# Attention and feed-forward layer on one core: dividing by the softmax sums with channels on partitions

## The edit

With channels on partitions a head's sum is one row, and its channels are 16 rows. `V` now has 16 ones beside the 16 channels of each head, so that `pv` gives the sum 16 times. For even quads of heads the channels come first, for odd quads the ones (`own_values`, `V_ODD`); even quads go to the bank `bEV`, odd ones to `bOD` (the two banks that were `bAV` and `bTR`). An octet is an even and an odd quad. ScalarE's `even_out` copies the even quad twice, once with the rows of the sums zeroed (`VE`), once with the rows of the channels zeroed (`DE`). VectorE's `merge` adds the odd quad's halves to them: `ON` holds 128 rows of channels and `DX` 128 rows of sums, the halves of each 32 rows exchanged. It takes the reciprocal of `DX` (256 columns) and exchanges the halves by a shuffle (`DP`). GpSimd multiplies (`normalise`), ScalarE copies the high part (`chan_hi`), GpSimd subtracts (`chan_lo`); for the last octet VectorE does the multiplication and the subtraction. All six turns of a batch are gone from TensorE, with `OT`, `normalise` and `chan_lo` in their old form.

Merges stand in VectorE's steps 13, 17, 21 and so on. `outp` waits chunk by chunk, and begins one step earlier (step 13 of the next batch instead of 14). The row maxima go through plain products of 72 columns (16 used, the rest zeros) with float32 output into the free half of `bEV`. The exponentials have 10 buffers in place of 8. Behind step 64 the order of gate strips, output products and transposes is new. The columns of the value weights and the rows of the output weights are permuted on the host side, where the weights were also arranged before. The warm-up products read a zeroed tile `T1` in place of `V`.

```diff
-R_PTS = 8
+R_PTS = 10
...
-        DENSE += [("outp", 1, b - 2, 1, g, 2)] if b > 1 else []
+        DENSE += [("outp", 1, b - 2, 1, g - 1, 2)] if b > 1 else []
...
-        DENSE += [("outp", 0, b - 1, 0, g + 14, 2)]
-        TURN += [(kind, n, b - 1, g + at) for kind, n, at in (("back", 0, 1), ("back", 1, 3), ("chan", 0, 5), ("back", 2, 9), ("back", 3, 11), ("chan", 1, 13))]
+        DENSE += [("outp", 0, b - 1, 0, g + 13, 2)]
...
+PIECE_STEPS = (2, 3, 6, 10)
...
+def split_at(g):
+    return [b * OCTS + c for b in range(B) for c in range(OCTS) if (b + 1) * PAIRS + PIECE_STEPS[c] == g]
...
+            nc.gpsimd.memset(T1[:, 0, :], 0.0).then_inc(S["v_init"], 1)
             for i in range(2):
-                nc.gpsimd.memset(V[:, i, :, :, :], 0.0).then_inc(S["v_init"], 1)
...
+                for first, at in ((0, D), (V_ODD, 0)):
+                    ones = V[:, i, :, first:first + V_ODD].rearrange("p t (h k) -> p t h k", k=2 * D)[:, :, :, at:at + D]
+                    nc.gpsimd.memset(ones, 1.0).then_inc(S["v_init"], 1)
...
+            def normalise(o):
+                c = o % OCTS
+                pool.wait_ge(S["dp"], o + 1)
+                pool.wait_ge(S["od"], o + 1)
+                nc.gpsimd.tensor_tensor(ON[:, c, :], ON[:, c, :], DP[:, :], ALU.mult).then_inc(S["on"], 1)
+
+            def chan_lo(o):
+                c = o % OCTS
+                pool.wait_ge(S["oh"], o + 1)
+                nc.gpsimd.tensor_tensor(OL[:, c, :], ON[:, c, :], OH[:, c, :].bitcast(F32), ALU.subtract).then_inc(S["ol"], 1)
...
+                if g > LAG_PV + 2 and (g - LAG_PV - 3) % 4 == 0:
+                    normalise((g - LAG_PV - 3) // 4)
+                for k in split_at(g):
+                    chan_lo(k)
...
-                nc.scalar.activation(MT[0:2 * OCT, g % 2, :], bAV[0:2 * OCT, T:T + P].bitcast(BF16), ACT.Copy).then_inc(S["mt_c"], 1)
+                nc.scalar.activation(MT[0:2 * OCT, g % 2, :], bEV[0:2 * OCT, T:2 * T], ACT.Copy).then_inc(S["mt_c"], 1)
...
+            def even_out(o):
+
+                act.wait_ge(S["pv"], 2 * o + 1)
+                wait(act, "od", o)
+                nc.scalar.activation(VE[:, :], bEV[:, 0:T], ACT.Copy, scale=K[:, K_LOW:K_LOW + 1])
+                nc.scalar.activation(DE[:, :], bEV[:, 0:T], ACT.Copy, scale=K[:, K_HIGH:K_HIGH + 1]).then_inc(S["ev"], 1)
+
+            def chan_hi(o):
+                n, c = divmod(o, OCTS)
+                act.wait_ge(S["on"], o + 1)
                 wait(act, "yp", n * NT)
-                nc.scalar.activation(OH[:, 2 * k:2 * k + 2, :], bTR[:, :].rearrange("p (c t) -> p c t", c=2), ACT.Copy).then_inc(S["oh"], 1)
+                nc.scalar.activation(OH[:, c, :], ON[:, c, :], ACT.Copy).then_inc(S["oh"], 1)
...
-                if g >= LAG_PV and g % 2 == 0:
-                    pv_out((g - LAG_PV) // 2)
+                if g >= LAG_PV and (g - LAG_PV) % 4 == 0:
+                    even_out((g - LAG_PV) // 4)
...
-            def normalise(n, u):
...
-                nc.vector.reciprocal(r, src[:, :, D:D + 1]).then_inc(S["rd"], 1)
...
+            def merge(o):
+
+                n, c = divmod(o, OCTS)
+                low, high = K[:, K_LOW:K_LOW + 1], K[:, K_HIGH:K_HIGH + 1]
+                dve.wait_ge(S["pv"], 2 * o + 2)
+                dve.wait_ge(S["ev"], o + 1)
+                nc.vector.scalar_tensor_tensor(out=DX[:, :], in0=bOD[:, 0:T], scalar=low, in1=DE[:, :], op0=ALU.mult, op1=ALU.add).then_inc(S["dx"], 1)
+                wait(dve, "ol", o - OCTS + 1)
+                nc.vector.scalar_tensor_tensor(out=ON[:, c, :], in0=bOD[:, 0:T], scalar=high, in1=VE[:, :], op0=ALU.mult, op1=ALU.add).then_inc(S["od"], 1)
+                dve.wait_ge(S["dx"], o + 1)
+                nc.vector.reciprocal(DX[:, :], DX[:, :]).then_inc(S["rd"], 1)
+                dve.wait_ge(S["rd"], o + 1)
+                wait(dve, "on", o)
+                nc.vector.stream_shuffle(DP[:, :], DX[:, :], SWAP).then_inc(S["dp"], 1)
...
-                for item in turned(g - 1):
-                    use(item)
+                if g > LAG_PV + 2 and (g - LAG_PV - 3) % 4 == 0:
+                    merge((g - LAG_PV - 3) // 4)
                 for item in ended(g - 1):
                     use(item)
...
-            normalise(B - 1, 2)
             silu_up(0, 0, 0)
-            normalise(B - 1, 3)
+            merge(NO - 1)
+            normalise_last()
             silu_up(1, 1, 1)
-            chan_lo(B - 1, 1)
+            chan_lo_last()
             truncate(0, 0, 0)
             residual(B - 1, 0, 0)
             residual(B - 1, 1, 1)
-            silu_up(2, 0, 2)
             for t in range(NT):
                 layernorm(B - 1, t)
+            silu_up(2, 0, 2)
...
-                        pe.wait_ge(S["ol"], m * 2 + 2)
+                    pe.wait_ge(S["ol"], m * OCTS + c + 1)
...
-                wait(pe, "ot", (4 * g + LAG_M - 1 - LAG_PV) // 2 + 1)
+                wait(pe, "ev", g - 1)
                 for t in range(NT):
-                    last = nc.tensor.transpose(bAV[0:2 * OCT, T + t * P // 2:T + (t + 1) * P // 2].bitcast(BF16),
-                                               MP[:, g % 2, t, :, :].rearrange("p k h -> p (k h)"), identb[:, 0, :])
+                    last = nc.tensor.matmul(bEV[0:MCOLS, T + t * P:T + (t + 1) * P], MP[:, g % 2, t, :], identb[:, 0, :], start=True, stop=True)
...
-                for item in turned(g):
-                    turn(item)
-                if g == NP + 2:
+                if g in (NP + 1, NP + 2):
                     pe.wait_ge(S["mx"], 2 * NP)
-                    gate(2, 2, 2, 0, 0)
-                if g == NP + LAG_ST:
+                    pe.wait_ge(S["gu_lo"], 3)
+                    last = strips(bG[0], 2, 0, (0, 1) if g == NP + 1 else (2, 3))
...
+                if g in (NP + 5, NP + 6):
+                    for c in (0, 1):
+                        dense(last_outp[g - NP - 5], c)
+
+            for item in last_outp:
+                dense(item, 2)
+            strips(bG[1], 3, 0, (1, 2, 3)).then_inc(S["g_mm"], 1)
+            for item in last_outp:
+                dense(item, 3)
             pe.wait_ge(S["pr"], 2 * NP)
...
+            strips(bU[0], 2, 1, range(NC)).then_inc(S["u_mm"], 1)
+            strips(bU[1], 3, 1, (0,))
             for item in DENSE[-2:]:
                 dense(item, 0)
+            strips(bU[1], 3, 1, (1, 2, 3)).then_inc(S["u_mm"], 1)
```

More of the change, by code:

```diff
@@ L38 @@
 NQ = NP // 2
+V_ODD = H // 2 * 2 * D
+V_ROW = 2 * V_ODD + 2 * D
+SWAP = [(i + D) % (2 * D) for i in range(2 * D)]
+MCOLS = 72
 MROWS = SROWS + 2 * OCT
@@ L527, in _ @@
                     x_hi(b + 2)
-                for item in turned(g):
-                    if item[0] == "chan":
-                        chan_hi(item[2], item[1])
+                for k in split_at(g):
+                    chan_hi(k)
                 for item in ended(g):
@@ L691, in use @@
                     rotate(b, n, at)
-                elif kind == "back":
-                    normalise(b, n)
-                elif kind == "chan":
-                    chan_lo(b, n)
                 elif kind == "outp":
@@ L904, in dense @@
                     last.then_inc(S[done], 1)
-            def turn(item):
-                what, n, m, _ = item
-                turn_free(item)
-                if what == "back":
-                    half, t = divmod(n, NT)
-                    groups = H // 8
-                    pe.wait_ge(S["ot"], m * 2 * groups + (half + 1) * groups)
-                    for g in range(groups):
-                        last = nc.tensor.transpose(bTR[:, g * P:(g + 1) * P], OT[:, half * groups + g, t * P:(t + 1) * P], ident)
-                    last.then_inc(S["ob"], 1)
-                else:
-                    pe.wait_ge(S["on"], m * 4 + 2 * (n + 1))
-                    for i in range(2):
-                        for t in range(NT):
-                            last = nc.tensor.transpose(bTR[:, i * T + t * P:i * T + (t + 1) * P],
-                                                       ON[:, t, (2 * n + i) * P:(2 * n + i + 1) * P], ident)
-                    last.then_inc(S["oT"], 1)
             def maxima(g):
@@ L967, in pv @@
                 b, g = divmod(q, H // 4)
-                wait(pe, "ot", q)
-                wait(pe, "mt_c", min((2 * q + LAG_PV - LAG_M) // 4 + 1, NO))
+                o, odd = divmod(q, 2)
+                if odd:
+                    wait(pe, "od", o)
+                else:
+                    wait(pe, "ev", o)
+                    pe.wait_ge(S["mt_c"], min(o + 2, NO))
+                dst, slot = (bOD if odd else bEV), odd * V_ODD + g // 2 * 8 * D
                 pe.wait_ge(S["pr"], 4 * q + 4)
@@ L996, in up @@
                 last.then_inc(S["u_mm"], 1)
-            pe.wait_ge(S["v_init"], 2)
-            for n in (16, 8):
-                nc.tensor.matmul(st_pair[:, 0, 0:32 * n], V[:, 0, 0, 0:4, :], V[:, 0, 0, 0:n, :], start=True, stop=True)
+            pe.wait_ge(S["v_init"], 1)
+            for n in (C, C // 2):
```

(15 more changed lines are left out.)

110 lines of the change are left out of this document (46 added, 64 removed).

## What the kernel has to compute

```python
def attention_fwd(x, wq, wk, wv, wo, n_heads=32):      # 16 channels per head
    xq, xk, xv = ((x @ w.T).reshape(B, T, 32, 16) for w in (wq, wk, wv))
    xq, xk = rotary_pos_emb(xq), rotary_pos_emb(xk)
    scores = einsum('bqhd,bkhd->bhqk', xq, xk) * 16 ** -0.5    # causal mask
    probs = softmax(scores, axis=-1)
    return einsum('bhqk,bkhd->bqhd', probs, xv).reshape(B, T, C) @ wo.T

x = layernorm(x + attention_fwd(x, ...))
inter = silu(x / 128 @ w_gate.T) * (x / 128 @ w_up.T)          # 1376 wide
inter_q = trunc(clip(inter * 128, -128, 127))
x = layernorm(x + trunc(clip(inter_q @ w_down.T * 128, -128, 127)))
```

## The kernel as it stood

| | |
|---|---|
| median of 3 executions | 405.21 us (403.88 to 406.24) |
| profiled execution | 403.42 us, of which 401.6 are the span from first to last instruction |
| busy share of the span | PE 93%, DVE 64%, ACT 54%, POOL 21% |
| granted TensorE clock, mean | 0.98 of full |

### One profiled run, no edit

The page is one execution under the profiler, slowest core; times in us unless marked ns, Lnnn a source line. Parts: engine busy times, 40 slices in busy tenths (PEclk is TensorE's granted clock), DMA queues, the critical chain, the costliest instruction groups (busy, mean ns, idle before and its releaser), DMA issues.

```text
span 401.6 us, 7269 instructions
## 1 busy us (share of the span) xinstructions
PE 371.6 (93%) x2532; PEld 286.4 (71%) x2532; DVE 256.7 (64%) x902; ACT 218.7 (54%) x417; POOL 83.9 (21%) x80
## 2 busy tenths in 40 slices
PE   7987987999889998988999998899999999999991
PEld 4765755777667776765776776688888888878880
DVE  5767776665666766588444446766555555548886
ACT  5785486766837758587554542454433344333331
POOL 4022022201122002250220001135023333111111
PEclk9999898999999999999999999899999999999997
DMA  8867939367470773937910400014022201001111
GB/s 277 319 129 157 154 78 154 65 138 113 79 140 7 123 155 60 225 63 159 209 58 7 159 0 0 8 46 158 2 78 78 78 26 27 0 2 52 53 54 52
DMA packets 79842, 37.61 MB, mean 94 GB/s; under 512 B 68672, under 2 KB 72896, under 8 KB 79808
## 3 DMA queue, kind: packets, MB, share of 16 engines
q1 hardware_dynamic: 76928, 35.08, 37.8%
q10 hardware_dynamic: 2880, 2.10, 2.6%
HBM read 17.24 MB, written 2.10 MB: 48 GB/s over the span
## 4 chain that ended last, share of the span: by engine, by line
PE 71%; DVE 7%; ACT 6%; DMA 5%; SPq 5%; issue 4%; POOL 1%; ACTq 1%; POOLq 0%; DVEq 0%
PE bank L836 6%; PE bank L838 5%; PE bank L837 5%; PE bank L978 5%; PE s_pair L836 5%; PE s_pair L838 5%; PE s_pair L837 5%; PE st_pair L838 4%; PE st_pair L836 4%; PE st_pair L837 4%; PE bank L1075 4%; PE bank L1076 4%; SPq L237 3%; PE st_pair L960 3%; DMA XR<-xT 3%
## 5 line engine op out<-in xcount | busy, mean ns | idle before, releaser
L635 DVE CUSTOM_DVE_ANT_0 SM<-s_pair,K 128x128 bf16<-128x128 f32 (+1 forms) x256 | 76.1, 353 | 54.3 <-PE s_pair L947 54.1
L423 ACT ACTIVATE PTS<-st_pair 128x384 f32<-128x384 f32 x128 | 56.1, 492 | 39.5 <-PE st_pair L963 34.2
L319 POOL TENSOR_TENSOR RQ<-RQ,QS 128x256 f32<-128x256 f32 x32 | 22.2, 693 | 119.2 <-ACT QS L402 119.1
L549 ACT ACTIVATE f_a<-f_c 128x512 f32<-128x512 f32 x22 | 13.9, 632 | 58.5 <-DVE f_c L765 58.5
L304 POOL TENSOR_TENSOR GL<-gu_raw,GH 128x1024 fp32r<-128x1024 f32 x11 | 26.9, 2446 | 80.3 <-ACT GH L466 80.3
L960 PE MATMUL st_pair<-identb,maskb 128*128 128x256 bf16 x128 | 35.9, 280 | 6.2 <-ACT PTS L423 6.1
L836 PE MATMUL bank<-WQH,XH 128*128 128x512 f32 x88 | 38.5, 437 | 0.0
L837 PE MATMUL bank<-WQL,XH 128*128 128x512 f32 x88 | 35.2, 400 | 0.0
L838 PE MATMUL bank<-WQH,XL 128*128 128x512 f32 x88 | 35.2, 399 | 0.0
L1075 PE MATMUL bank<-DH,IQ 128*128 128x512 f32 x88 | 34.4, 390 | 0.2 <-POOL DL L309 0.2
L1076 PE MATMUL bank<-DL,IQ 128*128 128x512 f32 x88 | 34.2, 389 | 0.0
(11 more groups left out here) (122 smaller groups left out, 865.0 us busy)
## 6 DMA issues: line engine op xcount, KB each, us to landing
gu_raw<-wgu SPq DMA_DIRECT2D x11, 512.0 KB, 4.5
w_raw<-wqkvo SPq DMA_DIRECT2D x6, 512.0 KB, 8.8
wd_raw<-wd SPq DMA_DIRECT2D x11, 256.0 KB, 3.1
RES<-x SPq DMA_DIRECT2D x4, 512.0 KB, 4.2
out<-o SPq DMA_DIRECT2D x8, 256.0 KB, 2.0
XR<-xT SPq DMA_DIRECT2D x3, 512.0 KB, 4.3
w_raw<-wqkvo ACTq DMA_DIRECT2D x4, 256.0 KB, 4.5
QT<-QS SPq DMA_TRANSPOSE x64, 3.6
```

What stands on the lines that cost most here:

```text
L423: nc.scalar.activation(PTS[:, (2 * p + half) % R_PTS, :], st_pair[:, half, 0:SW], ACT.Exp, scale=-1.0).then_inc(S["pr"], 1)
L635: last = nc.vector.tensor_tensor_reduce(out=SM[:, half, cols], in0=s_pair[:, half, cols], in1=above, scale=1.0, scalar=HUGE, op0=ALU.add, ...
```

## A guess before measuring

TensorE's own work was taken to bound batches 1 and 2, VectorE the first half of batch 3. Terms 7.8 + 2.5 - 0.3 + 0.5 - 3.5 - 2.2 = 4.8 us gave a forecast of 400.5 us, range 393 to 407.

## On the chip

Faster: a run takes 0.53% less time than it did.

The changed kernel takes 404.12 us (median of 20), the kernel before beside it 406.19 (20): a ratio of 0.9947, 95% interval 0.9925 to 0.9969. That is 2.1 us faster where 4.8 were forecast; 404.1 lies inside the range of 393 to 407. In the two profiled executions nothing is left of the gain: 401.8 us span after, 401.6 before. (They are not equally lucky: the one of before, 403.42 us, lies 2.8 under its median, that of the changed kernel, 403.64, 0.5 under its own.) The gain was made and given back inside the kernel, and the question is where.

The account below looks back on a forecast made before the run.

Parts of the forecast that it names:

- What a merge delays: Batches 1 and 2: merges in VectorE's queue delay the next maximum, so TensorE stalls at scores, 3.5 us lost.
- In the first half of batch 3 VectorE is itself the path: First half of batch 3: two merges replace cheaper divisions and a subtraction on VectorE, which sets the pace; 2.2 us lost.
- The reciprocal: VectorE's merge: a reciprocal of 256 columns takes R = 1.6 us, between bounds of 0.50 and 4.0.
- VectorE as the bound from 2.08 on: Rival: with R = 2.3 us VectorE's queue becomes the bound, slower at 407.4 us; decides from R = 2.08; chance 0.18.
- The turns: TensorE: 24 turns of four transposes go, 18 of them counted at 0.43 us each, 7.8 us gained.
- The waits that go: TensorE's waits on OL and on the exponentials at steps 30 and 46: 3.7 us in all, 2.5 counted as gain.
- The maxima: TensorE: two products of 72 columns replace two transposes of 16; 0.3 us lost, between nothing and 2.4.
- The fills and the start: Start: shorter warm-up fill, extra constants, a fill of MP and reordered weights cost nothing visible beside the loads.
- The tail: From step 70 on: gain of 2.1 - R = 0.5 us, with no change counted for the granted clock.
- ScalarE gave nothing back: Rival: ScalarE gives the saving back, waits on exponentials and OL stay and new ones come; 405.1 us; chance 0.15.
- within 0.5%: Whole kernel: a measured time within half a per cent, 2 us, of no change; chance 0.24.

Follow-up runs that it names:

- E4: Changed kernel plus 12, 14 and 8 products of idle data on TensorE ahead of the scores of steps 35, 51 and 55: 402.30 us, 0.9901 to the kernel before.
- E9: Changed kernel with the reciprocal of the last octet alone left out: 403.36 us, 0.9957 to the kernel before.
- E5: Changed kernel with the second output product of a batch put back one step later, where it stood before: 400.10 us, 0.9858 to the kernel before.
- E12: E5 with the second gate-and-up split queued earlier and the reciprocals and shuffles of octets 9, 10, 11 deferred to steps 56, 58, 59: 398.87 us, 0.9838.
- E2: Changed kernel with the reciprocal taken twice in every merge: 428.24 us, 1.0545 to the kernel before.
- E6: Kernel before with one line of the change alone, the second output product one step earlier: 406.27 us, 0.9985 to the kernel before.
- E15: E5 with the second load of gate and up weights behind the second octet's transposes of batch 3, its split at step 54: 401.7 us, 0.9886.
- E1: Changed kernel with the reciprocal left out of every merge: 397.83 us, 0.981 to the kernel before.
- E8: Changed kernel with merges one step later, first two gate-and-up loads behind batch 3's second-octet transposes, their splits at steps 50 and 52: 406.12 us, 1.0003.

## Looking back

### Why the prediction was wrong

**The step that failed** is the price of VectorE's queue, in the two places where the prediction gave it: "What a merge delays" (3.5 us in batches 1 and 2) and "In the first half of batch 3 VectorE is itself the path" (2.2 us). The mechanism was right, the sizes were not; and two things were put at nothing, the lower clock behind the new waits in the batches, and a second hold in batch 3, the transposes. That 404.1 still lies in the range owes something to luck: misses of both signs meet in it.

*Batches 1 and 2.* Measured from the steps' lengths against before less the turn: step 1 of batch 2 costs 1.5 us at the scores, as forecast (1.6), and 1.9 more in steps 35 and 36; step 5 costs 1.2 in each batch (0.8 counted); step 9 costs 0.5 in each (0.15 counted). Together 6.9 instead of 3.5. Of the missing 3.4, 1.5 is the clock behind one wait (E4); in E9's execution, without that fall, it is 5.4 instead of 3.5. The prediction saw in rows 10 what a wait can do to the clock, and applied it to the tail alone. The stretch from step 16 to 48 gains 2.6 on equal work, as turns 5.2, waits 2.6 and maxima 1.6 (both below) less 6.9 come to 2.5.

*Batch 3.* From step 48 to 63 5.3 us are lost where 1.0 was counted: on equal work 4.3 up to step 55 and 1.0 behind it. Steps 55 and 56 run at a granted clock of 0.65 behind two waits (8.61 us; 5.98 before); in E9's execution the clock stays at 1.00 there (6.02), and the whole stretch loses 3.1. And the loss was added to the gains of the earlier batches as if these came through: the stretch has a second hold, the transposes, that ends at its own time, so a kernel that comes earlier waits longer. Before, ScalarE waited 0.55 us for them at that place, and the prediction has no row of it; it shows only when TensorE and VectorE come earlier (E5, E12).

**The reciprocal** was nearly right: 1.74 for 1.6, over a fixed 0.164 that is 6.2 ns a column. By the prediction's own rule (each 0.1 us of R costs 1.0) this alone takes 1.4 of the forecast 4.8; it is part of the prices above. Its rival, VectorE as the bound from 2.08 on, is what E2 shows from the other side: with 3.5 us of reciprocals per merge, 24 us slower. The Trainium skill, "VectorE: DVE Perf Modes", section "First, the fixed hardware budget", gives a repeat count of 8, from which the prediction's estimate was 2.3 us; the trace, with 1.74, decides.

**The turns** gave what was counted where a step shows one alone (step 19: 2.78 to 2.36). **The waits that go**, 2.5: the first output product's move brings about 2.0 of it (E5, steps 29 to 33 and 45 to 47, less turns and maxima); the second's brings 0.56 in batch 2 and costs 3.4 there, and nothing in the kernel before (E5, E6).

**The maxima** had the wrong sign. TensorE's timeline in step 37, from the last scores to the first product behind the maxima, before and after:

```profile
132.92 0.27 PE L947 MATMUL s_pair<-QT 96*128 96x256 bf16 x1
133.12 0.28 PE L932 MATMUL bank<-identb,MP 128*16 128x128 bf16 x2
133.33 0.28 PE L960 MATMUL st_pair<-identb,maskb 128*128 128x256 bf16 x1
```

```profile
133.15 0.27 PE L957 MATMUL s_pair<-QT 96*128 96x256 bf16 x1
133.25 0.28 PE L943 MATMUL bank<-identb,MP 128*72 128x128 bf16 x2
133.37 0.27 PE L970 MATMUL st_pair<-identb,maskb 128*128 128x256 bf16 x1
```

It takes 0.41 us with the transposes and 0.22 with the plain products, though one of either lasts about as long (220 and 226 ns). The step falls from 3.10 to 2.46, 0.2 more than its turn. Four of the eight such steps between 16 and 48 show this alone (0.62 to 0.65 us less); taken for all eight it is a gain of 1.6 us, where the prediction counted 0.2 lost.

**The fills and the start** cost nothing that can be told from the start's own spread.

**The tail** came out as counted, but for the clock. Of the 5.0 us from step 63 to the end, 3.35 lie ahead of the second half's gates; 1.4 of these are the half output product that now stands ahead of step 63, and 2.0 are left for the 1.8 counted. The other 1.65 come behind them, where the granted clock differs. In the changed kernel's tail, TensorE's timeline and the window behind the last wait:

```profile
244.13 0.50 PE L871 MATMUL bank<-WOH,OH 128*128 128x512 f32 x1 [2.23 <-DVE OL L702]
...
250.81 0.41 PE L931 MATMUL bank<-K,Y 128*128 128x128 f32 x2 [1.62 <-DVE Y L717]
```

```profile
254.35:258.00 3.65, 3.65 (x18) 3.02 (x17) 2.48 (x5) 1.50 (x4) 0.00 (x0) 1.00 0.00 0
```

The clock is 1.00 where it was 0.50. That is not the change's doing for sure: E6, whose tail is that of before with the same two waits (1.79 and 1.55), kept 1.00 too and was 1.5 us shorter there, and E15 fell to 0.57 behind its waits and was 1.6 longer. The same waits can fall on either side.

**The rivals.** ScalarE gave nothing back by itself: TensorE's waits on the exponentials are 6.7 us, against 6.1 before; it becomes the next hold once VectorE is relieved (11.5 in E1). The chance that was short is that of "within 0.5%": 0.24, for a result that lies on its edge.

### What to carry to other kernels

Work moved onto an engine with 36% idle time is not free if it stands in one queue ahead of what the bound engine waits for: count the queue between two of its deadlines, step by step, and where two new pieces of work fall into one step, separate them first (E5: 4 us for one line). Give a wait of the bound engine that is over a us a possible second price, the lower granted clock behind it (1.5 us behind a wait of 1.4 us, in one execution of two). When two stretches are compared, count that they hold the same work. And before gains of early stages are added up, look for a later stage that ends at a time of its own.

### What the runs showed of the hardware

- A reciprocal of 256 columns on VectorE takes 1.74 us, of 16 columns 0.25; operations of 256 columns beside it 0.44 to 0.48.
- A power of 256 columns on GpSimd takes 41.1 us; a multiplication of as many 0.72, a power of one column 0.55.
- Some operations of VectorE stand still while GpSimd subtracts 1024 columns (2.4 us): 16 columns take 2.29 us instead of 0.17 (E1), a layer norm 2.57 instead of 0.55 (E8). The Trainium skill, "SBUF — State Buffer", section "SBUF: two separate sides", tells of a port pair that VectorE and GpSimd hold by turns for a whole instruction; these rows agree. From E1, VectorE and then GpSimd:

```profile
175.69 2.29 DVE L672 TENSOR_SCALAR MP<-nb 128x16 bf16<-128x16 f32 x1
178.01 0.59 DVE L674 SCALAR_TENSOR_TENSOR MP<-nb,MP 128x16 bf16<-128x16 f32 x1
```

```profile
175.59 2.36 POOL L317 TENSOR_TENSOR GL<-gu_raw,GH 128x1024 fp32r<-128x1024 f32 x1
```

- A wait of TensorE of 1.4 us was followed by 7.6 us at granted clocks of 0.71 and 0.84 in the changed kernel's execution, and by 1.00 in E9's, with the same wait. With products of idle data in three such waits the mean clock of an execution was 0.974 to 0.986 in place of 0.960 to 0.976 (E4).
- From the last scores to the product behind the maxima it takes 0.41 us with two transposes of 16 columns in between, 0.22 with two plain products of 72.
